# Image patches embedded ahead of the batch loop, three images to a tile, with a later feed-forward stage

### Which function is being tuned?

```python
def reference(...):
    h = _L0_tok_ref(x, W, b, cls_token, pos_embedding, gamma, beta)   # patches @ W + b, + position, layernorm
    h = concatenate([h, txt], axis=1)                                 # 37 + 77 = 114 rows, 256 columns
    h = h + _L0_attn_ref(_layernorm(h), W_dq, W_uq, W_dkv, W_uk, W_uv, W_o)
    h = h + _L0_ffn_ref(_layernorm(h), w_gate, w_up, w_down)          # silu(gate) * up, 1024 wide, then down
    return h
```

### What does the change do?

Batch 0 and batch 1 still get a tile of two images each. The other twelve images are embedded in four tiles of three images (111 partitions), two during batch 0 and two during batch 1; a tile's patches are gathered by three DMAs, and its rows go to `tokn` and from there by DMA to each image's rows in `h`. The bias and position are added by a thirteenth matmul against the identity, and the statistics read PSUM. Both images have one row order, one store and equal masks. FFN(i-1, 0) and FFN(i-1, 1) now both run in batch i, and the last down projection of a batch falls in the batch after that. Batch 1 is unrolled, the loop covers batches 2 to 6, and the FFN of both last images runs behind the loop, with spare banks. Loads come in another order, and the weights' loads wait for nothing.

```diff
+GROUP = 3
+TRIPLE = GROUP * IMG
+WHOLE = 2
+TILES = WHOLE + 2 * (PAIRS - WHOLE) // GROUP
...
-        pat = sb("pat", [P, PK, ROWS])
-        emb = sb("emb", [P, E])
+        pat = sb("pat", [P, WHOLE, PK, ROWS])
+        pat3 = sb("pat3", [P, TILES - WHOLE, PK, TRIPLE])
+        tokn = sb("tokn", [P, TILES, E])
...
+            def load_patches(t):
+                if t < WHOLE:
+                    sp.dma_start(pat[:, t], patches[t]).then_inc(ld_pat[t], 16)
+                    return
+                for m, n in enumerate(tile_images(t)):
+                    at = n % 2 * B_AT
+                    sp.dma_start(pat3[:, t - WHOLE, :, m * IMG:(m + 1) * IMG], patches[n // 2][:, :, at:at + IMG])\
+                        .then_inc(ld_pat[t], 16)
...
+            def place_tokens(t):
+                sp.wait_ge(s_tok, t + 1 - WHOLE)
+                if t != WHOLE:
+                    sp.wait_ge(ld_tok, tokens_landed(t - 1))
+                for m, n in enumerate(tile_images(t)):
+                    sp.dma_start(h[0:IMG, n], tokn[m * IMG:(m + 1) * IMG, t]).then_inc(ld_tok, 16)
...
             sp.dma_start(query[:], w_query).then_inc(ld_query, 16)
+            load_patches(0)
             sp.dma_start(w_emb[:], tok_w.rearrange("(k p) e -> p k e", p=P)).then_inc(ld_emb, 16)
+            sp.dma_start(rows[0:ROWS], tok_rows).then_inc(ld_row, 16)
             sp.dma_start(attn[:], w_attn).then_inc(ld_attn, 16)
-            sp.wait_ge(ld_row, N_ROW)
-            sp.wait_ge(ld_attn, N_ATTN)
+            load_patches(1)
...
+            load_ffn(wg_f, w_gateT, EK)
+            load_ffn(wu_f, w_upT, EK)
+            load_ffn(wd_f, w_downT, IK)
+            load_patches(WHOLE)
+            load_patches(WHOLE + 1)
...
+            sp.dma_start(h[IMG:T, 2:BATCH], txt[2:BATCH].rearrange("n t e -> t n e")).then_inc(ld_txt, 16)
+            for t in range(WHOLE + 2, TILES):
+                load_patches(t)
+            for t in range(WHOLE, TILES):
+                place_tokens(t)
...
         def _(dve):
...
             def iteration(i, last=False):
...
+                row_max(i, 0)
+                if first:
+                    embed_stats(1)
+                    sum_abs(2, wd_f)
+                    embed_norm(1)
+                if not first:
+                    centre(i - 1, 1)
+                if first:
+                    ln1_stat(i + 1, 0)
+                if not last:
+                    ln1_stat(i + 1, 1)
+                if not (first or second):
+                    ffn_out(i - 2, 1)
+                if not first:
+                    gate(i - 1, 0, 0)
+                    input_max(i - 1, 1)
...
         def _(pe):
...
             def iteration(i, last=False):
...
                 scores(i, 0)
+                if first:
+                    embed(1)
+                if not (first or second):
+                    transpose_hid(i - 2, 1)
+                if not first:
+                    project_v(i)
+                if second:
+                    embed(4)
+                    pe.wait_ge(wternary, 1)
+                if not first:
+                    gate(i - 1, 0, 0)
+                if not (first or second):
+                    down(i - 2, 1)
                 scores_T(i, 0)
                 transpose_max(i, 0)
...
+                if not first:
+                    up(i - 1, 0, 0)
+                    gate(i - 1, 0, 1)
+                add_max_mask(i, 0, 0)
+                if not first:
+                    up(i - 1, 0, 1)
+                add_max_mask(i, 0, 1)
...
                 scores(i, 1)
...
+                transpose_y(i, 0)
                 if not last:
                     transpose_xn(i + 1)
...
+                    transpose_hid(i - 1, 0)
+                    project_q(i + 1)
+                    transpose_fx(i - 1, 1)
+                    down(i - 1, 0)
+                    gate(i - 1, 1, 0)
+                transpose_max(i, 1)
                 scores_T(i, 1)
...
+                if first:
+                    embed(2)
                 values(i, 1)
+                if first:
+                    embed(3)
+                transpose_fx(i, 0)
+                transpose_y(i, 1, last)
...
+            transpose_hid(end - 1, 1)
+            gate(end, 0, 0, END_BANKS)
...
+            down(end - 1, 1)
+            transpose_fx(end, 1, True)
+            gate(end, 1, 0, LAST_BANKS)
```

More of the change, by code:

```diff
@@ L187, in fusion_kernel @@
         ld_txt = sem("ld_txt")
-        ld_pat = sem("ld_pat")
-        stored = sem("stored")
+        ld_pat = [sem(f"ld_pat_{t}") for t in range(TILES)]
+        ld_tok = sem("ld_tok")
+        stored = [sem("stored_first"), sem("stored_second")]
         set_dve = sem("set_dve")
@@ L298, in _ @@
[L298 to L316, removed]
@@ L318, in _ @@
-            load_patches(1)
[L319 to L326, removed]
+            load_patches(1)
+            one = P * (BANKS + 2) + (1 + HPB) * T
+            sp.dma_start(const_h[:, 0:one], consts[:, 0:one]).then_inc(ld_const, 16)
@@ new lines, in _ @@
+            sp.dma_start(const_h[:, one:], consts[:, P * (BANKS + 2):one]).then_inc(ld_const, 16)
+            load_ffn(wg_f, w_gateT, EK)
[3 more added lines that the diff above has]
+            load_patches(WHOLE + 1)
+            for m in range(GROUP):
+                sp.dma_start(rows3[m * IMG:(m + 1) * IMG], tok_rows[0:IMG, 0:2]).then_inc(ld_row3, 16)
+            sp.dma_start(rows[ROWS:TRIPLE, 2:4], tok_rows[0:TRIPLE - ROWS, 2:4]).then_inc(ld_row3, 16)
@@ L328, in _ @@
+            sp.dma_start(h[IMG:T, 2:BATCH], txt[2:BATCH].rearrange("n t e -> t n e")).then_inc(ld_txt, 16)
[3 more added lines that the diff above has]
+                place_tokens(t)
+            for n in range(BATCH):
+                store(n)
+            sp.wait_ge(ld_tok, tokens_landed(TILES - 1))
+            for x in range(2):
+                sp.wait_ge(stored[x], PAIRS * 16)
         @block.gpsimd
@@ L539, in _ @@
             act.wait_ge(set_halves, 1)
-            evac_k(0)
-            sum_abs(0, wg_f)
+            evac_k(0, S_ps[:, 0])
+            sum_abs(0, wg_f, wg)
+            sum_abs(1, wu_f, wu)
             iteration(0)
-            with act.Fori(1, PAIRS - 1) as i:
+            iteration(1)
+            with act.Fori(2, PAIRS - 1) as i:
                 iteration(i)
             iteration(PAIRS - 1, last=True)
[L546 to L553, removed]
+            end = PAIRS - 1
+            evac_hT(end - 1, 1)
+            tanh(end, 0, 0, END_BANKS)
+            tanh(end, 0, 1, END_BANKS)
+            tanh(end, 1, 0, LAST_BANKS)
+            tanh(end, 1, 1, LAST_BANKS)
+            quant(end, 0)
+            quant(end, 1)
+            evac_hT(end, 0, S_ps[:, 0])
+            evac_hT(end, 1)
         @block.vector
@@ new lines, in embed_rows, with embed_norm @@
+            def embed_rows(out, a, b, done):
+                dve.scalar_tensor_tensor(out, embn[a:b], e_rs[a:b], bet[a:b], ALU.mult, ALU.add).then_inc(done, 1)
+            def embed_norm(t):
+                dve.wait_ge(s_ers, t + 1)
+                dve.wait_ge(s_embn, t + 1)
+                if t < WHOLE:
+                    for x, at in ((0, 0), (1, B_AT)):
+                        embed_rows(h[0:IMG, t * 2 + x], at, at + IMG, s_h[x])
+                else:
+                    embed_rows(tokn[0:TRIPLE, t], 0, TRIPLE, s_tok)
@@ L609, in row_sum, with ln1_norm, row_max @@
-            def row_sum(i, x):
+            def ln1_norm(i, x):
+                if x == 1:
+                    dve.wait_ge(s_ars, i + 1)
+                    if i is not 0:
+                        dve.wait_ge(s_xnT_ps, i)
+                dve.tensor_scalar(xn[0:T, x], hrow(i, x), a_mv[0:T, x, 0:1], a_rs[0:T, x:x + 1],
+                                  ALU.subtract, ALU.mult).then_inc(s_xn, 1)
+            def row_max(i, x):
+                n = i * 2 + x
+                for p in range(2):
+                    dve.wait_ge(s_s_ps, n * 4 + p * 2 + 2)
+                    if n is not 0 and p == 0:
+                        dve.wait_ge(s_nmp, n * 2)
+                    dve.tensor_reduce(nmax[0:T, p * 2 * HPB:(p + 1) * 2 * HPB].rearrange("p (j c) -> p j c", j=2),
+                                      S_ps[0:T, p * 2:p * 2 + 2, 0:HPB * T].rearrange("p j (c k) -> p j c k", c=HPB),
+                                      AX_X, ALU.max, negate=True).then_inc(s_nmax, 1)
@@ new lines, in iteration @@
+                if not first:
+                    ln2_aggr(i - 1, 1)
+                row_max(i, 0)
+                if first:
+                    embed_stats(1)
+                    sum_abs(2, wd_f)
+                    embed_norm(1)
+                if not first:
+                    centre(i - 1, 1)
+                if first:
+                    ln1_stat(i + 1, 0)
+                if not last:
+                    ln1_stat(i + 1, 1)
+                if not (first or second):
+                    ffn_out(i - 2, 1)
@@ new lines, in iteration @@
+                if not first:
```

(281 more changed lines are left out.)

374 lines of the change are left out of this document (160 added, 214 removed).

### What does the profiler show before the change?

How to read it: one execution, slowest core, us unless ns; L and a number is a source line. 1 busy time by engine, 2 the same in 40 slices (tenths; PEclk the granted TensorE clock), 3 DMA queues, 4 the chain that set the end, 5 groups by cost and what they waited for, 6 DMA issues and landing times.

```text
span 306.7 us, 6388 instructions
## 1 busy us (share of the span) xinstructions
PE 234.9 (77%) x2294; PEld 164.9 (54%) x2294; DVE 212.8 (69%) x479; ACT 130.7 (43%) x179; POOL 73.7 (24%) x205
## 2 busy tenths in 40 slices
PE   2857877389879887988797879787978787774612
PEld 1635646156567556755675567556756655452402
DVE  0245567638977996799679967996798675767460
ACT  1124265405364536453645364436443644253220
POOL 1010122014231423142314231423142313031300
PEclk9989979959999999999999999999999997979565
DMA  7895100001000100010001000100000000000000
GB/s 215 295 379 116 40 0 3 0 0 43 17 2 16 40 15 0 15 40 15 0 15 40 15 0 15 40 15 0 15 0 15 0 17 0 17 0 15 17 0 15
DMA packets 7653, 11.58 MB, mean 38 GB/s; under 512 B 645, under 2 KB 5621, under 8 KB 7642
## 3 DMA queue, kind: packets, MB, share of 16 engines
q1 hardware_dynamic: 7182, 10.79, 12.0%
q10 hardware_dynamic: 460, 0.64, 0.7%
HBM read 9.56 MB, written 1.87 MB: 37 GB/s over the span
## 4 chain that ended last, share of the span: by engine, by line
PE 38%; DVE 21%; issue 15%; POOL 11%; ACT 9%; DMA 3%; DVEq 1%; POOLq 1%; SPq 0%; ACTq 0%
PE U_ps L962 5%; PE M L824 5%; PE G_ps L937 4%; POOL f_rs L371 4%; PE S_ps L859 3%; DVE ga L654 3%; PE S_ps L855 3%; DMA w_emb<-tok_w 3%; ACT th L482 3%; PE M L918 3%; DVE hid L660 3%; PE S_ps L884 3%; PE U_ps L949 2%; PE M L898 2%; POOL nmax_p L358 2%
## 5 line engine op out<-in xcount | busy, mean ns | idle before, releaser
L486 ACT ACTIVATE hq<-hid,hs 114x1024 f32<-114x1024 f32 x16 | 18.4, 1148 | 53.2 <-DVE hs L676 53.2
L364 POOL TENSOR_TENSOR h<-h,y 114x256 f32 (+1 forms) x16 | 11.6, 723 | 112.8 <-DVE y L615 112.8
L605 DVE TENSOR_REDUCE nmax<-S_ps 114x8 f32<-114x912 f32 x32 | 35.1, 1101 | 4.9 <-PE S_ps L859 4.8
L824 PE MATMUL M<-xnT,w_qkv 128*128 128x228 f32 x128 | 29.7, 377 | 6.2 <-ACT xnT L445 5.6
L654 DVE SCALAR_TENSOR_TENSOR ga<-th,G_ps 114x512 f32<-114x512 f32 x30 | 20.6, 688 | 17.8 <-ACT th L482 17.7
L482 ACT ACTIVATE th<-G_ps,xs 114x512 f32<-114x512 f32 x30 | 20.6, 687 | 21.8 <-PE G_ps L937 21.7
L824 PEld LDWEIGHTS M<-xnT,w_qkv 128*128 128x128 f32 x128 | 24.7, 198 | 9.7 <-issue 6.4
L472 ACT ACTIVATE prob<-S_ps 114x912 f32<-114x912 f32 x32 | 28.1, 936 | 1.4 <-PE S_ps L884 1.4
L937 PE MATMUL G_ps<-wg,fxT 128*114 128x512 bf16 x60 | 18.6, 391 | 11.3 <-DVE fxT L649 8.5
L868 PE MATMUL S_ps<-qT,kT 32*114 32x114 f32 x512 | 17.9, 278 | 10.2 <-DVE nmax L605 10.2
L660 DVE TENSOR_TENSOR hid<-ga,U_ps 114x512 f32<-114x512 f32 x30 | 20.6, 688 | 4.7 <-PE U_ps L949 2.9
(11 more groups left out here) (122 smaller groups left out, 435.7 us busy)
## 6 DMA issues: line engine op xcount, KB each, us to landing
pat<-patches SPq DMA_DIRECT2D x8, 303.0 KB, 2.9
wg_f<-w_gateT SPq DMA_DIRECT2D x1, 1024.0 KB, 4.9
wu_f<-w_upT SPq DMA_DIRECT2D x1, 1024.0 KB, 7.2
wd_f<-w_downT SPq DMA_DIRECT2D x1, 1024.0 KB, 9.6
out<-res SPq DMA_DIRECT2D x8, 114.0 KB
w_emb<-tok_w SPq DMA_DIRECT2D x1, 768.0 KB, 8.4
attn<-w_attn SPq DMA_DIRECT2D x1, 640.0 KB, 9.5
h<-txt SPq DMA_DIRECT2D x1, 539.0 KB
```

The costliest lines, as they stand in the source:

```text
L605: dve.tensor_reduce(nmax[0:T, p * 2 * HPB:(p + 1) * 2 * HPB].rearrange("p (j c) -> p j c", j=2), S_ps[0:T, p * 2:p * 2 + 2, 0:HPB * T].rea ...
L824: mm = pe.matmul(M1[:, f * 2 * T:(f + 1) * 2 * T], w_qkv[:, k, s * E + f * P:s * E + (f + 1) * P], xnT[:, k], start=k == 0, stop=k == EK - 1)
```

### How fast was the old version?

| | |
|---|---|
| median of three runs | 308.42 us (307.87 to 311.98) |
| the profiled execution | 308.58 us, span 306.7 us |
| TensorE matmul / weight load busy | 234.9 / 164.9 us |
| VectorE, ScalarE, GpSimd busy | 212.8, 130.7, 73.7 us |
| chain that ended last | TensorE 38%, VectorE 21%, issue 15%, GpSimd 11%, ScalarE 9%, DMA 3% |

### What happened to the run time?

Run time went up by 5.3%.

The changed kernel is slower: 326.37 us (median of four, 325.60 to 327.05) against 310.17 us (307.87 to 311.98, the three runs above and one more), a ratio of 1.0526 with a 95% interval of 1.0431 to 1.0621. The profiled execution took 327.05 us, its span is 325.2 us. Executions of one kernel differ here by up to 2.5%, and where some took over 1.5% longer than the fastest (three of ten in the second experiment, two of four in the last), the time given is the median of the others.

What follows compares the result with a forecast made beforehand. TensorE and VectorE together were taken to bound the loop, each waiting for the other in queue order. 308.4 - 21 (batches) - 1 (start) + 2 (end) = 288 us, taken as 287 for better overlap; range 276 to 301.

Steps and rivals of the forecast that it cites:

- The loop: Loop batches without embedding: 27.0 us instead of 30.52; five and the last one save 6 x 3.5 = 21 us.
- the last with the end: Last batch counted among the six saving 3.5 us each; last stretch of 28.7 us gains gate and up, plus 1 to 2.
- The step that failed: Start of the kernel: loses the bias addition and one wait, minus 1 us.
- The forecast's strongest rival: Load order: text queues behind 4,608 pieces, VectorE stands in batch zero, 16 us exposed, 321 us; slower had chance 0.06.
- Batch 0: First batch: loses its hidden layer but takes three tiles, about even.

Runs made afterwards that it cites:

- the second experiment: The changed kernel with the wait for the three-image rows and their addition moved to just before the first three-image tile's statistics: 311.45 us, ratio 1.0085 to the kernel before.
- the last: The 291.37 us kernel with all three edits, its placed rows sent as 32 and 5 partitions with one semaphore for each tile: 283.1 us.

### Why was the prediction wrong?

The forecast was 287 us, faster; the change measured 326.4 against 310.2.

**The loop was right in kind and too small.** It was said that removing the embedding would lower the busy times of a batch, its floors, from 26.63 to 23.8 us on TensorE and from 25.06 to 22.5 on VectorE, and that a batch would take 27.0 instead of 30.52. Measured: 23.8 and 22.1 busy, and 25.2 us. Keeping 3.2 of the old 3.9 us above TensorE's busy time was the error; 1.4 us were left. That the later FFN brought this is likely, but no run tested it alone. Five batches gained 26.5 us, and the last with the end another 5.6, 32 in all, where 21 for six batches and a loss of 1 to 2 at the end had been entered. (The forecast counted six batches at 30.52 us in the kernel before; there were five, and batch 1 took 33.1.)

**The step that failed was the start.** It was entered as 1 us less, for a bias addition and a wait that go. The first attention scores came 34.0 us later, at 62.1 instead of 28.1 us. This is the main cause of the slowdown: with three edits to the loads and waits of the start alone, and everything else as the change has it, the kernel took 291.4 us, 5.6% faster than the kernel before. One by one the three gained 15.4, 14.9 and 4.6 us, together 35.0. Two things made up most of the loss.

First, the 101 rows of bias, position and norm weights went in one transfer, where the kernel before has two, of 96 + 5 partitions. They arrived at 27.4 us, and the issue of the attention weights behind them stalled for 7.58 us. Cut at 96 + 5 and nothing else changed, they arrived at 10.5, the stall fell to 0.35 us and the kernel took 311.0 us. Cut at 53 + 48 they arrived at 21.4 and the kernel took 318.2. Same bytes, same number of transfers: the partition count decides. (In the kernel before they were there at 6.2 us, loaded first and by ScalarE's queue; the 4 us that remain to 10.5 were not taken apart.) The forecast priced loads by bytes and by pieces, and never looked at the shape of that transfer, though the 96 + 5 was there to read in the kernel before.

The Trainium skill, "DMA: Bandwidth & Descriptors", in the section "Why a DMA increments its semaphore by 16 and not by 1", says that a transfer is split over the largest number of DMA engines up to 16 that divides the slowest dimension of both its sides: 16 for 96 or 48 partitions, one for 101, 53 or 37. The runs agree in their order (10.5, 21.4 and 27.4 us), and so do the packet records in their traces: the first 55 of the 101 rows' 4 KB packets ran one after another, from 7.30 to 16.91 us, while cut at 96 + 5 all 101 ran side by side, from 6.67 to 9.60 us. By this rule the divisors count, and not that a number is odd, as was expected before the run with 53 + 48.

Second, an addition for the three-image tiles was placed on VectorE ahead of the first normalisation, and its rows stood far back in the load queue. VectorE waited there for 20.0 us, for work needed only late in batch 0. The place in the load queue is only part of this: 8.3 us passed before the last of these rows was issued, and 11.7 while they landed. They go in transfers of 37 partitions, and from 41.7 to 52.3 us nearly all their packets, too, ran one after another; no run cut these transfers. With the addition moved to late in batch 0, and nothing else changed, the kernel took 311.5 us. That is 14.9 us of the 20.0, because the next wait in VectorE's queue appeared: 6.9 us for text.

**The forecast's strongest rival named the right place and the wrong carrier.** It put the danger in the load order, with VectorE stopped in batch 0 by text queued behind 4,608 pieces of 148 bytes, and priced it at 321 us, with 82 ns for a packet. That price did not hold: the load queue carried 9,159 packets more, which at 82 ns would have raised its share of the DMA engines by 14 points, and the share rose from 12.0% to 12.4%. With a tile's patches in one block instead, and nothing else changed, one execution took 321.8 us, 4.6 us less, of which 2.0 us were gained before the first scores. The text wait was real, but hidden behind the longer waits for rows; its 6.9 us showed once VectorE no longer stood before the rows for three images.

**Batch 0 was entered as about even and lost 2.7 us; batch 1 had no term and lost 13.9.** One part is shown: the rows of three images are moved to their places by transfers of 37 partitions that take 5.9 us to land, and the next tile's transfers wait for that; in batch 1 VectorE stood for 8.3 us. In transfers of 32 + 5 and without the wait between tiles, the landing took 2.9 us, the stop 4.1, and the kernel 283.1 us in place of 291.4. The rest, two embedding tiles in batch 1 and VectorE's tile work between TensorE's, was not separated.

### What carries over to other kernels?

Price a load by its shape as well as its bytes: a partition count like 101 or 37 made a transfer two to three times slower here than 96 + 5 or 32 + 5 (25.2 us from issue to use instead of 8.4, and 5.9 to land instead of 2.9), and the 101 held up the issues behind it. A wait costs what its place in the engine's queue makes it cost, so when loads are reordered, go down each consumer's queue and ask which wait now comes first and when its data was issued. Work out the first batch as carefully as the loop: here the loop gained more than was forecast, and the first 62 us lost it.

### What did the runs show of the hardware that was not expected?

One transfer can stall the issue of the next: behind the 404 KB over 101 partitions, the issue of 640 KB took 7.58 us; behind the same bytes as 96 + 5 it took 0.35.

A wait can cost more than its length through TensorE's clock. In the kernel with the three edits to its start, VectorE waits in batch 1 for placed rows until 77.5 us and then takes the row maxima that TensorE needs. TensorE stands idle for 5.87 us and then runs slower. Its TensorE in that batch (start, us, instruction, idle time before it and what ended it):

```profile
80.08 1.90 PE L994 MATMUL S_ps<-qT,kT 32*114 32x114 f32 x32 [5.87 <-DVE nmax L654]
...
87.81 4.50 PE L931 MATMUL M<-w_emb,pat 128*111 128x256 f32 x12 [2.05 <-DVE embn L609]
```

Its stretches: the idle time, what followed, and the twelve matmul records of a tile's embedding (the granted clock is the third figure from the end):

```profile
74.20:80.10 5.90, 0.03 (x5) 0.03 (x4) 2.59 (x5) 0.69 (x1) 0.00 (x0) 0.81 0.03 12
80.10:87.80 7.70, 5.66 (x46) 3.66 (x47) 4.92 (x14) 2.88 (x4) 3.50 (x12) 0.70 0.00 1
87.80:92.20 4.40, 4.39 (x13) 3.31 (x14) 2.85 (x9) 0.00 (x0) 0.23 (x1) 0.61 0.03 6
```

With the rows placed in 32 + 5 partitions the idle time is 1.72 us, and the same twelve ran at full clock:

```profile
81.12 2.81 PE L932 MATMUL M<-w_emb,pat 128*111 128x256 f32 x12 [2.09 <-DVE embn L609]
```

```profile
75.30:81.10 5.80, 3.73 (x46) 2.23 (x47) 4.93 (x14) 2.85 (x4) 3.49 (x12) 1.00 0.00 1
81.10:83.80 2.70, 2.68 (x13) 2.22 (x14) 2.63 (x9) 0.00 (x0) 0.24 (x1) 1.00 0.02 5
```

The two levels are 2.4 GHz at 1.00 and 1.2 GHz at 0.50, where the clock lies throughout the long wait of the changed kernel (40 to 47 us). The loss is not fixed: with the patches in one block and the same wait (5.85 us idle), the twelve matmuls took 2.81 us. This fits batch 1 taking from 44.1 to 47.0 us at one and the same wait. The Trainium skill's page "TensorE: Matmul & The Clock Gate", in its section "What's actually happening", says that the clock is throttled by default and that activity releases it. The rows agree in that the clock is at the lower level in the long wait and at the upper one in the busy loop (1.00); no row here tests the default (the first 2.6 us, before any matmul, read 1.00).
